# Four graph layers on eight cores: the hypergraph product K as two rounded passes over a split operand

**Profiler page.** How to read it: one execution, slowest core, us unless ns; L and a number is a source line. 1 busy time by engine, 2 the same in 40 slices (tenths; PEclk the granted TensorE clock), 3 DMA queues, 4 the chain that set the end, 5 groups by cost and what they waited for, 6 DMA issues and landing times. The chain is left out here.

```text
span 238.0 us, 4864 instructions; the slowest of 8 cores (235.5 to 238.0 us)
## 1 busy us (share of the span) xinstructions
PE 220.6 (93%) x1472; PEld 202.5 (85%) x1472; DVE 176.0 (74%) x592; ACT 143.7 (60%) x311; POOL 114.1 (48%) x153
## 2 busy tenths in 40 slices
PE   4979999995999999999999999999999999999850
PEld 3678999995999998999899999898999989888740
DVE  0145366839685788988888889987899867994883
ACT  2164788555568835657465727756465776787714
POOL 1015268549259263885555124437085343525542
PEclk9999999999799999999999999999999999999997
DMA  5992224201000000000000000000000100111013
GB/s 118 314 295 93 66 61 55 66 3 44 22 1 3 0 1 3 1 3 0 1 3 0 0 3 1 0 0 4 1 4 0 44 3 9 36 44 47 1 45 132
DMA packets 8441, 9.11 MB, mean 38 GB/s; under 512 B 856, under 2 KB 7263, under 8 KB 8416
## 3 DMA queue, kind: packets, MB, share of 16 engines
q1 hardware_dynamic: 8404, 8.80, 12.7%
q10 hardware_dynamic: 12, 0.01, 0.0%
HBM read 6.70 MB, written 2.10 MB: 37 GB/s over the span
## 5 line engine op out<-in xcount | busy, mean ns | idle before, releaser
L1334 POOL TENSOR_TENSOR ln_rstd<-ln_var_eps,neg_half 128x2 f32<-128x2 f32 x32 | 22.8, 712 | 36.3 <-DVE ln_var_eps L1031 35.9
L851 ACT ACTIVATE x<-x,ln_shift,ln_rstd 128x256 f32<-128x256 f32 x48 | 26.1, 593 | 7.7 <-POOL ln_shift L1338 7.5
L550 PE MATMUL bank<-w2c_hi,hT_hi 128*128 128x256 f32 x64 | 19.0, 297 | 0.0
L551 PE MATMUL bank<-w2c_lo,hT_hi 128*128 128x256 f32 x64 | 18.0, 281 | 0.0
L552 PE MATMUL bank<-w2c_hi,hT_lo 128*128 128x256 f32 x64 | 18.0, 281 | 0.0
L1021 DVE BATCH_NORM_STATS2 ln_stats<-x 128x6 f32<-128x256 f32 x48 | 17.7, 411 | 0.0
L1360 POOL TENSOR_TENSOR y<-y,bk_sum 128x512 f32<-128x512 f32 x8 | 10.3, 1285 | 14.3 <-ACT y L811 14.3
L1317 POOL TENSOR_TENSOR incT_w<-incT,edge_inv 128x256 f32<-128x256 f32 x8 | 5.8, 722 | 22.5 <-DVE edge_inv L1091 22.5
L1346 POOL TENSOR_TENSOR x<-x,b_b_rows 128x512 f32<-128x512 f32 x8 | 10.3, 1285 | 8.6 <-DVE x L1187 5.5
L1123 DVE SCALAR_TENSOR_TENSOR h_act<-bank,deg_inv,hyp_b_row 128x512 f32<-128x512 f32 x16 | 11.9, 743 | 3.2 <-issue 2.2
L550 PE MATMUL bank<-w_hop_hi,x3T_hi 128*128 128x512 f32 x32 | 14.0, 436 | 0.0
(11 more groups left out here) (181 smaller groups left out, 838.9 us busy)
## 6 DMA issues: line engine op xcount, KB each, us to landing
x_in<-in_x SPq DMA_DIRECT2D x8, 256.0 KB, 4.1
out<-y SPq DMA_DIRECT2D x8, 256.0 KB, 2.2
adjT<-in_adjT SPq DMA_DIRECT2D x8, 128.0 KB, 2.4
x<-in_w SPq DMA_DIRECT2D x3, 256.0 KB, 5.9
qkv<-in_w_hop SPq DMA_DIRECT2D x2, 384.0 KB, 9.5
h_act<-in_hyp_w1T SPq DMA_DIRECT2D x1, 512.0 KB, 8.9
y<-in_hyp_w2T SPq DMA_DIRECT2D x1, 512.0 KB, 9.9
w_qkv_raw<-in_w_qkv SPq DMA_DIRECT2D x1, 384.0 KB, 11.6
```

Of the source, the lines that this page charges most:

```text
L550: mm(dst, lhsT[0], rhs[0], start=start, stop=False)
L551: mm(dst, lhsT[0], rhs[1], start=False, stop=False)
L851: nc.scalar.activation(buf[p][:, g, :], buf[p][:, g, :], ACT.Identity, bias=shift[n][p][:, g:g + 1], scale=rstd[n][p][:, g:g + 1]).then_in ...
L1334: gp.tensor_tensor(rstd[n][p][:], var_eps[n][p][:], neg_half[:], ALU.pow).then_inc(rooted[n].sem, 1)
```

**Old kernel.**

| | before |
|---|---|
| time, median of 3 (us) | 240.04 (239.77 to 240.5) |
| time of the profiled execution (us) | 239.75 |
| its span, slowest core (us) | 238.0 |
| spans of the 8 cores (us) | 235.5 to 238.0 |
| TensorE matmul busy | 220.6 us, 93% |
| VectorE busy | 176.0 us, 74% |
| ScalarE busy | 143.7 us, 60% |
| GpSimd busy | 114.1 us, 48% |
| granted TensorE clock, mean of the core | 0.985 |

**Computes.**

```python
H = (adj != 0).astype(x.dtype)
w = adj.reshape(N, -1)[:, :C]                 # first row of adj
Dn = jnp.einsum('nce,ne->nc', H, w)
Dn = jnp.where(Dn > 0, 1.0 / Dn, 0.0)
Be = H.sum(axis=1)
Be = jnp.where(Be > 0, 1.0 / Be, 0.0)
m = Be[:, :, None] * jnp.einsum('nce,nch->neh', H, xw)
out = Dn[:, :, None] * jnp.einsum('nce,neh->nch', H, m)
```

**Change tried.** K's operands become tiles of the rounded format. The incidence is 0 or 1, and stays one tile; the reciprocal edge size is split by VectorE into a rounded part and a rest, GpSimd multiplies the incidence by each, and VectorE does the same with the weights, now two columns wide (N + 2). TensorE runs two matmuls for each graph, which accumulate. Room for the added tiles comes from shorter rings (`qak`, `leaky`) and from placing `w2_mean` in a tile of `hop1`. Four small loads of bias rows now share one semaphore.

```diff
-        w2_mean = sb("w2_mean", [P, F])
...
-        incT = ring("incT", 2, [P, G, N])
-        incT_w = ring("incT_w", 2, [P, G, N + 1])
+        incT = ring("incT", 2, [P, G, N], F32R)
+        incT_w = ring_halves("incT_w", 2, [P, G, N + 2])
+        edge_inv_parts = ring_halves("edge_inv_parts", 2, [P, G])
...
-        qak = ring("qak", 2, [P, G, DA])
+        qak = ring("qak", 1, [P, G, DA])
...
-        leaky, e_exp, alphaT = (ring(n, 2, [P, G, N]) for n in ("leaky", "e_exp", "alphaT"))
+        leaky = ring("leaky", 1, [P, G, N])
+        e_exp, alphaT = (ring(n, 2, [P, G, N]) for n in ("e_exp", "alphaT"))
...
+        w2_mean = hop1.tiles[1][:, 0, :]
...
-        loads = (("w1",), ("vec_cols",), ("w2",), ("w3",), ("gcn_b3", "hyp_b2"), ("hyp_b1",), ("dif_bk",), ("dif_ab",), ("hyp_w1T",),
+        loads = (("w1",), ("vec_cols",), ("w2",), ("w3",), ("gcn_b3", "hyp_b2", "hyp_b1", "dif_bk"), ("dif_ab",), ("hyp_w1T",),
...
                 for g in range(G):
-                    last = mm(bank[:, g * (N + 1):(g + 1) * (N + 1)], incT[p][:, g, :], incT_w[p][:, g, :], start=True, stop=True)
+                    dst = bank[:, g * (N + 2):(g + 1) * (N + 2)]
+                    mm(dst, incT[p][:, g, :], incT_w[p][0][:, g, :], start=True, stop=False)
+                    last = mm(dst, incT[p][:, g, :], incT_w[p][1][:, g, :], start=False, stop=True)
...
-                copy(flat(kdeg[p]), bank_of("k", p)[:, 0:G * (N + 1)]).then_inc(k_sb.sem, 1)
+                copy(kdeg[p][:], bank_of("k", p)[:, 0:G * (N + 2)].rearrange("p (g n) -> p g n", g=G)[:, :, 0:N + 1]).then_inc(k_sb.sem, 1)
...
                 v.reciprocal(edge_inv[p][:], edge_floor[p][:]).then_inc(size_inv.sem, 1)
+                after(dve, size_inv, p)
+                v.tensor_scalar(edge_inv_parts[p][0][:], edge_inv[p][:], 1.0, None, ALU.mult).then_inc(inv_parts.sem, 1)
+                after(dve, inv_parts, p, 1)
+                v.tensor_tensor(edge_inv_parts[p][1][:], edge_inv[p][:], edge_inv_parts[p][0][:].bitcast(F32),
+                                ALU.subtract).then_inc(inv_parts.sem, 1)
...
-                v.tensor_copy(incT_w[p][:, :, N], adjTs[p][:, :, 0]).then_inc(weight_set.sem, 1)
+                v.tensor_copy(incT_w[p][0][:, :, N:N + 2], adjTs[p][:, :, 0:2]).then_inc(weight_set.sem, 1)
+                after(dve, weight_set, p, 1)
+                v.tensor_tensor(incT_w[p][1][:, :, N:N + 2], adjTs[p][:, :, 0:2], incT_w[p][0][:, :, N:N + 2].bitcast(F32),
+                                ALU.subtract).then_inc(weight_set.sem, 1)
...
-                gp.tensor_tensor(incT_w[p][:, :, 0:N], incT[p][:], edge_inv[p][:].unsqueeze(2).broadcast_to([P, G, N]),
-                                 ALU.mult).then_inc(inc_w_made.sem, 1)
+                for part in range(2):
+                    gp.tensor_tensor(incT_w[p][part][:, :, 0:N], incT[p][:].bitcast(F32),
+                                     edge_inv_parts[p][part][:].bitcast(F32).unsqueeze(2).broadcast_to([P, G, N]),
+                                     ALU.mult).then_inc(inc_w_made.sem, 1)
```

More of the change, by code:

```diff
@@ L420, in graph_block_kernel @@
         inc_made, size_floor, size_inv, weight_set, inc_w_made = (
-            signal("inc_made", 2), signal("size_floor"), signal("size_inv"), signal("weight_set"), signal("inc_w_made"))
+            signal("inc_made", 2), signal("size_floor"), signal("size_inv"), signal("weight_set", 2), signal("inc_w_made", 2))
+        inv_parts = signal("inv_parts", 2)
         k_ps, k_sb = signal("k_ps"), signal("k_sb")
@@ L501, in spread_w2 @@
                 sp.wait_ge(w2_stored, 16)
-                sp.dma_start(w2_mean[:], w2_rows_dram[0, :].partition_broadcast(P)).then_inc(w2_spread, 16)
+                sp.dma_start(w2_mean, w2_rows_dram[0, :].partition_broadcast(P)).then_inc(w2_spread, 16)
                 sp.dma_start(hyp_shift[:], w2_rows_dram[1, :].partition_broadcast(P)).then_inc(w2_spread, 16)
@@ L1003, in w2_centre @@
                 for h in range(HC):
-                    v.scalar_tensor_tensor(raw["w2c"][:, h, :], hyp_w2T[:, h, :], gamma_col[:, h:h + 1], w2_mean[:],
+                    v.scalar_tensor_tensor(raw["w2c"][:, h, :], hyp_w2T[:, h, :], gamma_col[:, h:h + 1], w2_mean,
                                            ALU.mult, ALU.subtract).then_inc(mean_off, 1)
@@ L1081, in edge_sum @@
                 after(dve, inc_made, p)
-                v.tensor_reduce(edge_size[p][:], incT[p][:], AX.X, ALU.add).then_inc(size_sum.sem, 1)
+                v.tensor_reduce(edge_size[p][:], incT[p][:].bitcast(F32), AX.X, ALU.add).then_inc(size_sum.sem, 1)
             def edge_floor_(p):
@@ L1313, in inc_w @@
             def inc_w(p):
-                after(pool, size_inv, p)
+                after(pool, inv_parts, p)
                 after(pool, inc_made, p)
                 after(pool, k_ps, incT_w.before(p))
-                gp.tensor_tensor(incT_w[p][:, :, 0:N], incT[p][:], edge_inv[p][:].unsqueeze(2).broadcast_to([P, G, N]),
-                                 ALU.mult).then_inc(inc_w_made.sem, 1)
+                for part in range(2):
+                    gp.tensor_tensor(incT_w[p][part][:, :, 0:N], incT[p][:].bitcast(F32),
+                                     edge_inv_parts[p][part][:].bitcast(F32).unsqueeze(2).broadcast_to([P, G, N]),
+                                     ALU.mult).then_inc(inc_w_made.sem, 1)
             def h1_lo_(p):
```

**Estimate beforehand.** TensorE was taken as the limit where the change acts, busy for all 30 us from 100 to 130 us. Sum: 240.04 - 0.2 (matmuls) + 0.4 (preparation) + 0.3 (merged loads) = 240.5 us, range 238.6 to 243.6.

**Effect.** Run time stayed within half a per cent, up by 0.36%.

The changed kernel takes 241.15 us (median of 11 runs) against 240.35 us for the kernel before, timed beside it (11 runs). The ratio is 1.0036, 95% interval 1.0019 to 1.0053: slower by 0.36%, some 0.8 us. One run of each kernel took some 10% longer, with a lower granted clock on one die, and the ratio leaves both out.

The account below looks back on a forecast made before the run.

Parts of the forecast that it names:

- slower: Outcome for the whole kernel's time, given chance 0.38, against faster 0.26 and within 0.3% 0.36.
- the sum's three terms: Added to 240.04 us: -0.2 for K's matmuls on TensorE, +0.4 for K's preparation, +0.3 for the merged loads.
- K's price on TensorE: K's four rounded matmuls a pair replacing two fp32 ones: TensorE gains 0 to 0.8 us over eight pairs, 0.2 taken.
- a floor of about 0.1 us for every record: On TensorE at K: 64-column records cost 0.10 us each, so four rounded matmuls cost 0.4 to 0.5 us.
- The rival of a price by columns: K's rounded matmuls have no floor, about 0.06 us each: saves 2.2 us, less 0.7 of delays, ending at 238.5 us.
- that of the fp32 price: K's narrow rounded matmul costs two fp32 records, 0.25 us: 0.5 us more a pair, 4 us in all, 244.7 us.
- The merged loads: Ahead of the first pair, the first bias matmul, already waiting 1.9 us, waits some 0.3 us more.
- will now wait for the last of four rows, some 0.3 us more: First bias matmul, ahead of the first pair: its 1.9 us wait for its row grows by an estimated 0.3 us.
- The preparation of K: Added VectorE (4.5 us) and GpSimd (5.0 us) work mostly hides behind TensorE; 0.4 us shows near the start.
- I expect 0.4 us of it to show: Near the start, where TensorE waits: of K's delay of about 1 us a pair, 0.4 us shows.

**Why the prediction was right, and where it was not.**

The time, 241.15 us, lies in the range of 238.6 to 243.6 us, near the 240.5 us that were called likeliest. Of the three outcomes "slower" had the largest chance, and it came, though the interval of the ratio, 1.0019 to 1.0053, reaches into the 0.3% that counted as no change. That the time came so near is in part luck: of the sum's three terms two were too small, and a fourth was missing; their errors cancel in part. The main cause of the slowdown is the shared semaphore of the four bias rows, which alone costs 1.1 us. With the first row's own semaphore given back, all else in the change comes to nothing that can be told from zero (ratio 0.9989, interval 0.9968 to 1.001): 1.1 us more for K's preparation, against a small gain on TensorE and a fall of its clock that most cores are spared.

- **K's price on TensorE** was forecast as a floor of about 0.1 us for every record, however few its columns, so that four rounded matmuls cost 0.4 to 0.5 us a pair. They start 0.11 us apart and take 0.48 us, against 0.50 before. The mechanism held; the gain is 0.02 to 0.05 us a pair, 0.2 to 0.4 us in all. The rival of a price by columns (2.2 us saved) and that of the fp32 price (4 us lost) both fell. The Trainium skill, "TensorE: Matmul & The Clock Gate", section "LDWEIGHTS (loading the stationary operand)", puts a weight load at columns / 1.2 ns; for 128 columns that makes an estimate of 107 ns. The traces agree with it in size, at 0.11 us between starts; that the weight load is what sets the floor, no run here shows.
- **The merged loads** were forecast at 0.3 us and are the main cause of the slowdown. With the kernel before changed in this alone, so that its first bias product waits for all four rows, it took 241.40 us against 240.24, ratio 1.0044 (1.0024 to 1.0063); with the changed kernel's first row given back its own semaphore it took 239.83 us, 0.9989 of the kernel before, where the whole change is at 1.0036. Both ways the price is 1.1 us. Mis-sized was the step "will now wait for the last of four rows, some 0.3 us more": TensorE's first large product starts 1.3 us later in the mean of the cores (10.31 against 9.03 us) and 2.0 us later on the slowest core. Before, the wait for the row of `dif_bk` ran under the first bias product, which takes 2.04 us: only one core of eight waited for that row at all, for 0.4 us, until 6.8 us. Now the first product itself waits for it, until 4.1 to 7.1 us by core. And the time is that of the slowest core, so a core on which that row comes late counts most.
- **The preparation of K** was forecast as hidden but for 0.4 us near the start. From 100 to 130 us it is hidden, as argued, and it is near the start too: up to the third K the cores of both kernels have the same spread. It shows in between. From the third K to the sixth, cores whose clock stays up take 50.8 to 50.9 us without the low parts' preparation and 52.0 to 52.1 us with it, so it costs 1.1 to 1.2 us. The step that failed is "I expect 0.4 us of it to show": it priced the added VectorE operations by 0.19 us each, 4.5 us in all, where they take 7.2 us, and it took a single length for an operation whose length depends on what GpSimd does. A cast of four elements took 1.79 us because a 1.85 us GpSimd operation had started just ahead of it, where it takes 0.16 us alone, and TensorE then waited 1.1 us for what stood behind it in VectorE's list; at the sixth K a cast took 1.00 us in the same way, and TensorE waited 1.1 us where it had waited 0.5. That these meetings are the whole price is read from the timelines; no run moved the casts alone. The Trainium skill, "SBUF — State Buffer", section "SBUF: two separate sides", says of the port pair shared by VectorE and GpSimd that it "is an exclusive lock, not a bandwidth split": a GpSimd operation, or a VectorE operation in a two-port mode or with two inputs in SBUF, holds it from start to end, and the other waits. The trace agrees with such a lock, as the two casts ended within 0.03 us of the GpSimd operation ahead of them; in which mode a cast ran, no row shows.
- **The clock** was missing from the sum. The kernel before waits 2.6 us ahead of its fourth K, and on seven of eight cores the granted clock then falls to 1.2 GHz for some 3.4 us (0.66 over the window from 60 to 65 us on the slowest core). That costs such a core 1.1 to 1.5 us between the third and the sixth K. With ten matmuls whose result nobody uses put into that wait and nothing else changed, it took 238.45 us against 240.24, and no core's clock fell there. In the changed kernel the same wait is 1.5 us: counted from the third K, TensorE arrives there 1.7 us later, while the VectorE work that it waits for ends only 0.5 us later. No core's clock fell there in the profiled execution. So the two costs of the change, 1.1 us each, came out as 0.8 us in all.

That the shorter wait is what spares the changed kernel the fall is argued from these traces, not isolated: with the first row's own semaphore given back, the same 1.5 us wait was followed by a fall on two of eight cores. The smaller edits, the shorter rings of `qak` and `leaky` and the strided copy out of K, were not tried alone; no wait in the trace names them.

**What to carry to other kernels.**

Before loads are put on one semaphore, ask which wait was first and what ran under the later ones: a shared semaphore makes the first consumer wait for the last load, on the unluckiest core. Here that cost 1.1 us. Price a small VectorE operation by what GpSimd is doing when it will run, not by its own length: the same cast took 0.16 and 1.79 us. And look at the granted clock right behind TensorE's longest wait: filling one wait of 2.6 us was worth 1.8 us, more than the 0.8 us of the change under study.

**What the runs showed of the hardware.**

- A wait of 2.6 us of an otherwise busy TensorE was followed by a lower granted clock on seven of eight cores in one kernel and on five of eight in two others; 1.5 us on none of eight and on two of eight; 0.4 us on none.
- In the kernel before, a core whose clock fell took 52.0 to 52.4 us from its third K to its sixth, against 50.9 us on the core whose clock stayed up.
- Sixteen matmuls of the same form ahead of the first K took 2.2 us on one core of the kernel before and 3.6 us on another; the cause is open.
- A VectorE cast of 128x4 elements took 0.16 us clear of GpSimd's long operations, and 1.79 and 1.00 us where a GpSimd operation had started 0.09 and 0.31 us ahead of it; both ended within 0.03 us of that operation.
- A load of three short rows, issued fourth behind three others on its queue, let TensorE start its first bias product between 4.12 and 7.10 us on the eight cores of one execution.
